# Graph network on one core: in the first layer all eight tiles of a round gathered by GpSimd, none looked up by TensorE

**Profiler page.** How to read it: one execution, slowest core, us unless ns; L and a number is a source line. 1 busy time by engine, 2 the same in 40 slices (tenths; PEclk the granted TensorE clock), 3 DMA queues, 4 the chain that set the end, 5 groups by cost and what they waited for, 6 DMA issues and landing times. The chain is left out here.

```text
span 11651.6 us, 198957 instructions
## 1 busy us (share of the span) xinstructions
PE 8274.5 (71%) x55867; PEld 6058.3 (52%) x55867; DVE 6117.9 (53%) x13945; ACT 5280.4 (45%) x8550; POOL 8556.0 (73%) x9018
## 2 busy tenths in 40 slices
PE   5778888888887666666666776766666666666666
PEld 4667777666665444444444444444444444444444
DVE  9988888778876333333444444433333333333333
ACT  0146666555554444444444444434444444444444
POOL 6767777777772777777777777767777777777776
PEclk9789999999998888888888888878888888888888
DMA  2322222222222333333344434432222223332332
GB/s 75 63 44 53 54 53 53 53 53 54 53 52 50 95 95 95 97 95 96 96 103 103 103 100 103 103 79 69 69 69 69 69 69 72 72 72 72 72 72 58
DMA packets 1363893, 866.26 MB, mean 74 GB/s; under 512 B 896223, under 2 KB 1049840, under 8 KB 1362557
## 3 DMA queue, kind: packets, MB, share of 16 engines
q1 hardware_dynamic: 960162, 583.07, 18.3%
q0 software_dynamic: 287776, 227.99, 12.0%
q10 hardware_dynamic: 115376, 49.25, 1.7%
HBM read 627.59 MB, written 247.78 MB: 75 GB/s over the span
## 5 line engine op out<-in xcount | busy, mean ns | idle before, releaser
L2053 POOL DMA_INDIRECT edge_blk_g<-sender_part,idx_all x6256 | 5904.9, 944 | 2140.4 <-issue 1905.4
L157 POOL DMA_INDIRECT gather_ring<-sender_x,idx_all x2422 | 2291.1, 946 | 775.3 <-issue 770.4
L2188 DVE RECIPROCAL edge_blk_rs<-edge_blk_sd 128x8 f32<-128x8 f32 x782 | 158.7, 203 | 4509.5 <-ACT edge_blk_sd L2134 4329.9
L2140 ACT ACTIVATE edge_blk_h<-edge_blk_hps,vecs 128x512 f32<-128x512 f32 x782 | 537.3, 687 | 3958.0 <-PE edge_blk_hps L2107 3958.0
L2107 PE MATMUL edge_blk_hps<-ident,edge_blk_g 128*128 128x128 f32 x6256 | 1066.9, 323 | 1427.6 <-DMA edge_blk_g<-sender_part,idx_all 1425.5
L2122 ACT ACT_TABLE_LOAD x1564 | 2006.6, 1283 | 60.1 <-ACTq L1151 31.9
L2107 PEld LDWEIGHTS edge_blk_hps<-ident,edge_blk_g 128*128 128x128 f32 x6256 | 920.0, 224 | 2080.6 <-DMA edge_blk_g<-sender_part,idx_all 2033.6
L2102 PE MATMUL edge_blk_hps<-edge_blk_oha,edge_blk_win 128*128 128x512 f32 x1564 | 1026.1, 742 | 465.1 <-DVE edge_blk_oha L2172 441.3
L2090 PEld LDWEIGHTS edge_blk_yps<-w_edge_blk,edge_blk_h 128*128 128x128 f32 x6256 | 1149.5, 258 | 41.7
L2090 PE MATMUL edge_blk_yps<-w_edge_blk,edge_blk_h 128*128 128x128 f32 x6256 | 1148.6, 345 | 0.0
L1714 ACT ACT_TABLE_LOAD x782 | 1003.3, 1283 | 33.6 <-PEq L95 19.6
(11 more groups left out here) (284 smaller groups left out, 12741.1 us busy)
## 6 DMA issues: line engine op xcount, KB each, us to landing
edge_blk_e<-edge_state SPq DMA_DIRECT2D x782, 256.0 KB
edge_state<-fl_e SPq DMA_DIRECT2D x391, 256.0 KB
edge_blk_g<-sender_part,idx_all POOLq DMA_INDIRECT x6256
edge_blk_dlb<-local_dst SPq DMA_DIRECT2D x1564, 64.0 KB
edge_state<-edge_blk_new SPq DMA_DIRECT2D x391, 256.0 KB
gather_ring<-sender_x,idx_all POOLq DMA_INDIRECT x2422
edge_blk_win<-receiver_part SPq DMA_DIRECT2D x1564, 16.0 KB
fl_attr<-attr_slots SPq DMA_DIRECT2D x391, 32.0 KB
```

The costliest lines, as they stand in the source:

```text
L157: pool.indirect_dma_start(out=gr[:, n % RING, ring_place(j), :], out_offset=None, in_=table, in_offset=bass.IndirectOffsetOnAxis(ap=idx_al ...
L2053: pool.indirect_dma_start(out=g[n % QUAD][:, i, 64 * c:64 * c + 64], out_offset=None, in_=ps_d, in_offset=bass.IndirectOffsetOnAxis(ap=idx ...
L2140: nc.scalar.activation(h[n.half][:, :], h_ps[n.half][:, :], ACT.Silu, bias=col("b0")).then_inc(h_ok, 1)
```

**Old kernel.**

- median of 3 runs: 11671.05 us (11668.16 to 11673.8)
- profiled execution, its time: 11653.44 us
- its span in the profile: 11651.6 us
- PE, DVE, ACT, POOL busy, share of the span: 71%, 53%, 45%, 73%
- idle time of POOL between its gathers in the two stages: 37.6 us, to 605.1 us
- first and last copy out of the ring (DVE): 632.2 and 3707.6 us
- first gather of the first edge step: 3749.9 us
- a gather of the edge steps, 6256 of them: 0.944 us busy, 0.305 us "issue"; DVE busy three to four tenths there
- a subtraction for the table's parts in `edge_lists` (DVE, 4 of them): 0.98 us

**Reference program.**

```python
h = relu(layernorm(x))
xs = h * clip(out_degree, 1)[:, None] ** -0.5       # the table "sender_x"
x = x + zeros.at[dst].add(xs[src]) * clip(in_degree, 1)[:, None] ** -0.5
n = ln(mlp(relu(layernorm(x)))); e = ln(mlp(edge_attr))     # edge and node encoders
for s in range(2):
    e = e + ln(mlp(concat(e, n[src], n[dst])))
    n = n + ln(mlp(concat(n, segment_sum(e, dst))))
out = x + mlp(n)
```

**Modification.** Every tile of a round is gathered. The looked-up tile and all that served it go: the key lists and their loads, the three bf16 parts of the table, `hot`, `look` and `select`. The ring keeps 64 rounds, now of eight tiles. The rounds gathered ahead become 46 (368 gathers, before 53 rounds and 371), those from the unscaled table 40 (320 gathers, before 315).

```diff
-EARLY = 45
-AHEAD = 53
-PER = 7
+EARLY = 40
+AHEAD = 46
...
 def gather_sender_x(pool, n, gr, idx_all, table, g_in):
...
-    for j in range(PER):
+    for j in range(8):
         pool.indirect_dma_start(
-            out=gr[:, n % RING, ring_place(j), :], out_offset=None, in_=table,
+            out=gr[:, n % RING, j, :], out_offset=None, in_=table,
...
-        gr = ring.enter_context(nc.sbuf_tensor("gather_ring", [P, RING, PER, X_DIM], F32))
-        x_parts = ring.enter_context(nc.sbuf_tensor("sender_x_parts", [P, 3, KEYS // P, TOPS * X_DIM], BF16))
+        gr = ring.enter_context(nc.sbuf_tensor("gather_ring", [P, RING, 8, X_DIM], F32))
... edge_lists, SyncE, a block of 16384 edges
-                    sp.dma_start(key_d.rearrange("(k t p) -> k t p", p=P, t=P)[at].rearrange(
-                        "a t p -> (a t) p"), key_h[:, :]).then_inc(lists_out, 16)
... edge_lists, ScalarE and VectorE
-                    nc.scalar.activation(key_h[:, :], s_key[:, :], ACT.Copy)
-                    v.tensor_scalar(s_key[:, :], srow[:, :], KEYS - 1, None, ALU.bitwise_and)
... edge_lists, VectorE: the factors of the early rounds
-                    for j in range(PER):
+                    for j in range(8):
...
-                def rest_of_table(i, half):
-                    dve.wait_ge(part_cut, 2 * i + half + 1)
-                    left = halves_of[half].rearrange("p c h d -> p (c h d)")
-                    v.tensor_tensor(left, left, x_parts[:, i, 2 * half:2 * half + 2, :].rearrange("p c m -> p (c m)"),
-                                    ALU.subtract).then_inc(part_left, 1)
... first_layer, SyncE
-                    sp.dma_start(low_key[n.b][:, :], key_v[bass.ds(n.n, 1), PER, :].broadcast_to([P, P])).then_inc(key_in[n.b], 16)
... first_layer, TensorE
-                    wait(pe, x_ok, n)
...
-                def look(n):
...
-                    for c in range(KEYS // P):
-                        for k in range(3):
-                            ins = nc.tensor.matmul(x_ps[:, 0:TOPS * X_DIM], low_hot[n.half][:, P * c:P * c + P], x_parts[:, k, c, :],
-                                                   start=c == 0 and k == 0, stop=c == KEYS // P - 1 and k == 2)
...
-                    wait(pe, oh_ok, n.back(2))
                     sums(n.back(4))
                     turn(n.back(4))
-                    look(n.back(2))
... first_layer, VectorE
-                    landed(dve, g_in, n, 16 * PER)
+                    landed(dve, g_in, n, 128)
                     held(dve, passed)
-                    v.tensor_copy(gx[n.b][:, :, :, D:D + X_DIM].rearrange("p i c d -> p (i c) d")[:, 0:PER, :],
+                    v.tensor_copy(gx[n.b][:, :, :, D:D + X_DIM].rearrange("p i c d -> p c i d"),
...
                 def body(n, i=None, j=None):
-                    select(n.back(3))
                     attr_copy(n)
                     one_hots(n.back(2))
-                    hot(n.back(1))
                     squares(n.back(2))
```

More of the change, by code:

```diff
@@ L11 @@
 BF16 = mybir.dt.bfloat16
-F16 = mybir.dt.float16
 I32 = mybir.dt.int32
@@ L58 @@
 LIST_BLOCKS = 3
-EARLY = 45
-AHEAD = 53
-PER = 7
-KEYS = 4 * P
-TOPS = -(-N_TABLE // KEYS)
+EARLY = 40
+AHEAD = 46
 LO_CUTS = [0, 22, 43, 64, 86, 107, 128]
@@ L144, in every_round @@
             body(n)
-def ring_place(j):
-    return 2 * (j % TILES) + j // TILES
 def gather_sender_x(pool, n, gr, idx_all, table, g_in):
     if n >= QUAD:
-        pool.wait_ge(g_in[n % QUAD], n // QUAD * (16 * PER))
-    for j in range(PER):
+        pool.wait_ge(g_in[n % QUAD], n // QUAD * 128)
+    for j in range(8):
         pool.indirect_dma_start(
-            out=gr[:, n % RING, ring_place(j), :], out_offset=None, in_=table,
+            out=gr[:, n % RING, j, :], out_offset=None, in_=table,
             in_offset=bass.IndirectOffsetOnAxis(ap=idx_all[:, 8 * n + j:8 * n + j + 1].bitcast(U32), axis=0),
@@ L211, in gnn_kernel @@
         local_d = dram("local_dst", (SLOTS,), BF16)
-        key_d = dram("src_low_keys", (SLOTS,), F16)
         digit_d = dram("src_high_digits", (LIST_BLOCKS * BLOCK_E // ROUND, ROUND), BF16)
@@ L476, in gnn_kernel @@
         ring = ctx.enter_context(ExitStack())
-        gr = ring.enter_context(nc.sbuf_tensor("gather_ring", [P, RING, PER, X_DIM], F32))
-        x_parts = ring.enter_context(nc.sbuf_tensor("sender_x_parts", [P, 3, KEYS // P, TOPS * X_DIM], BF16))
-        edge_lists(nc, src_d, dst_d, base_d, local_d, key_d, x_parts, digit_d, xh_d, xg_d, base_sb, deg, row_f, row_bf, part_f, ident, count_sb, agg,
+        gr = ring.enter_context(nc.sbuf_tensor("gather_ring", [P, RING, 8, X_DIM], F32))
+        edge_lists(nc, src_d, dst_d, base_d, local_d, digit_d, xh_d, xg_d, base_sb, deg, row_f, row_bf, part_f, ident, count_sb, agg,
                    idx_all, loc_all, gr, g_in, edge_attr, attr_d, s_at, weight_parts)
@@ L484, in gnn_kernel @@
         nodes = dict(nc=nc, buf=buf, agg=agg, vecs=vecs, ident=ident, eps_c=eps_c, one_bf=one_bf)
-        first_layer(nc, idx_all, loc_all, gr, g_in, take_ok, key_d, x_parts, part_f, buf, attr_d, xg_d, edge_d, base_sb, agg, enc_w0, w1["edge_enc"], parts_of("edge_enc"), one_bf, sum_g, ident,
+        first_layer(nc, idx_all, loc_all, gr, g_in, take_ok, attr_d, xg_d, edge_d, base_sb, agg, enc_w0, w1["edge_enc"], parts_of("edge_enc"), one_bf, sum_g, ident,
                     row_f, vecs, eps_c, count_sb, raw, s_at, dict(
@@ L709, in _, with edge_lists @@
                         place(t, False)
-def edge_lists(nc, src_d, dst_d, base_d, local_d, key_d, x_parts, digit_d, xh_d, xg_d, base_sb, deg, row_f, row_bf, part_f, ident, count_sb, agg, idx_all, loc_all,
+def edge_lists(nc, src_d, dst_d, base_d, local_d, digit_d, xh_d, xg_d, base_sb, deg, row_f, row_bf, part_f, ident, count_sb, agg, idx_all, loc_all,
                gr, g_in, edge_attr, attr_d, s_at, weight_parts):
@@ L732, in edge_lists @@
         s_hi = sb("s_hi", [P, P], I32)
-        s_key = sb("s_key", [P, P], I32)
-        key_h = sb("key_h", [P, P], F16)
         n_lo, n_hi = len(LO_CUTS) - 1, len(HI_CUTS) - 1
@@ L741, in edge_lists @@
         high_c = sb("high_c", [P, LIST_BLOCKS, P], BF16)
-        hx = x_parts[:, :, :, :].rearrange("p k c m -> p (k c m)")[:, 0:2 * P * X_DIM].bitcast(F32).rearrange("p (q d) -> p q d", d=X_DIM)
+        hx = sb("hx", [P, P, X_DIM])
         rs, left = sb("rs", [P, P]), sb("left", [P, P])
@@ L745, in edge_lists @@
         hi_bc = [sb(f"hi_bc{i}", [P, ROUND], BF16) for i in range(3)]
-        lo_i, lo_e, fac = sb("lo_i", [P, EARLY * 8], I32), sb("lo_e", [P, EARLY * 8]), sb("fac", [P, EARLY * PER])
+        lo_i, lo_e, fac = sb("lo_i", [P, EARLY * 8], I32), sb("lo_e", [P, EARLY * 8]), sb("fac", [P, EARLY * 8])
         unsummed = sb("unsummed", [P, 2, 8, P], BF16)
@@ L759, in edge_lists @@
         passed, agg_zero = sem("passed"), sem("agg_zero")
-        stage_ok, table_in, part_cut, part_left = (sem(k) for k in ("stage_ok", "table_in", "part_cut", "part_left"))
-        halves_of = [one_lo[i][:, 0:2 * 2 * TOPS * X_DIM].bitcast(F32).rearrange("p (c h d) -> p c h d", c=2, d=X_DIM) for i in range(2)]
         split_ok, digits_out, hx_in, most_ok, root_ok, inverse_ok, rows_ok, rows_out, part_step, parts_ok, hot_ok, z_ok, picked_ok, lo_step, scaled, srow_ok = (
@@ L837, in _ @@
                     spread(r)
-                sp.wait_ge(lists_out, blocks * 32)
+                sp.wait_ge(lists_out, blocks * 16)
                 held(sp, passed)
@@ L847, in body @@
                         act.wait_ge(tr_done, k)
-                        act.wait_ge(lists_out, k * 32)
+                        act.wait_ge(lists_out, k * 16)
                     else:
                         act.wait_ge(zero_ok, 3)
-                    act.wait_ge(digits, k + 1)
-                    nc.scalar.activation(key_h[:, :], s_key[:, :], ACT.Copy)
                     nc.scalar.activation(local_f[:, :], drow[:, :], ACT.Identity, bias=minus_base[:, bass.ds(k, 1)]).then_inc(rows_f, 1)
@@ L903, in _ @@
                 v = nc.vector
-                v.memset(idx_all[:, FAST_BLOCKS * P:], 0)
                 v.memset(zeros[:, :], 0.0).then_inc(zero_ok, 1)
@@ L935, in body @@
                     dve.wait_ge(rows_in, k * 32 + 32)
-                    if later(k):
-                        dve.wait_ge(rows_f, k)
-                    v.tensor_scalar(s_key[:, :], srow[:, :], KEYS - 1, None, ALU.bitwise_and)
                     v.tensor_scalar(s_lo[:, :], srow[:, :], 127, None, ALU.bitwise_and)
@@ L962, in _ @@
                 dve.wait_ge(deg_ok, 1)
-                v.memset(halves_of[1][:, :, N_TABLE // KEYS:, :], 0.0).then_inc(stage_ok, 1)
                 v.tensor_copy(deg[0:NHI, :], d_ps[0:NHI, 0:P]).then_inc(zero_ok, 1)
@@ L999, in pick @@
                         dve.wait_ge(picked_ok, r - 1)
-                    for j in range(PER):
-                        at, to = 8 * r + j, PER * r + ring_place(j)
+                    for j in range(8):
+                        at = 8 * r + j
```

(75 more changed lines are left out.)

**Forecast.** Before, rounds at 7.1 us and gathers were close in pace; after, gathers bind the first layer. From 595 us, 2760 gathers (3450 us) and a 45 us tail start the next stage 340 us later: 12,010 us, range 11,975 to 12,045.

**Outcome.** The edit cost 2.8% of the run time.

| | before | after |
|---|---|---|
| median of 8 runs | 11667.91 us (11661.65 to 11673.8) | 11996.67 us (11995.42 to 11998.01) |
| profiled execution, its time | 11653.44 us | 11993.41 us |
| its span in the profile | 11651.6 us | 11991.6 us |
| PE, DVE, ACT, POOL busy | 71%, 53%, 45%, 73% | 67%, 44%, 44%, 75% |

The changed kernel takes 1.0282 times the time of the kernel before (95% interval 1.0271 to 1.0293), 329 us more.

The account below looks back on a forecast made before the run.

Parts of the forecast that it names:

- The bound of the kernel before: First layer before the change: rounds at 7.1 us, later ones slower; seven gathers cost 8.75 us, but 53 rounds gathered ahead.
- The price of a gather and the sum: First layer: 2760 gathers at 1.25 us take 3450 us, last near 4045 us; next stage near 4090 us, 340 us later.
- The boundary of the two stages: Ahead of the first layer: VectorE saves some 10 us, so the boundary moves from 605.1 us to near 595 us.
- The rounds alone: First layer without the look-up: rounds left to themselves would need about 5 us, 7.1 less 2.2.
- The copy out of the ring: In each round of the first layer: the copy was to grow by an eighth.
- Bound by gathers throughout the first layer: Changed first layer: eight gathers cost 10.0 us a round and set the pace throughout; the other engines' freed time becomes waiting.
- The way to the other side: First layer: VectorE stops holding GpSimd back, gathers about 1.0 us, rounds end near 3600 us, kernel 11,580 us; faster 0.02.

**Why the prediction was right.**

The main cause: in the first layer an indirect gather costs GpSimd 1.25 us, whether VectorE is busy for 89% of the time or for 45%, and the change adds 394 of them behind the point where the first layer starts, 488 us. 142 us of it went into the time for which GpSimd had been done ahead of the rounds when the layer ended, and 8 us came back before the layer started. The rest, 338 us, moved the end. With the look-up kept and the eighth gather added (40 early rounds and 46 ahead, as in the changed kernel) the kernel took 11991.5 us, against 11996.7 us for the whole change and 11667.9 us before.

**The bound of the kernel before** (rounds at 7.1 us and more, gathers at 8.75 us but far ahead): right. With six gathers a round in place of seven and the look-up kept it took 11662.0 us, the same time; with seven gathers and no look-up 11560.4 us, 107 us less. In the trace of before no round waited for a gather. So it was the round's own work, the look-up included, that ended its first layer. A reader who took GpSimd for the bound, for its 76% of busy time from 1000 to 2000 us or for 8.75 us against 7.1 us, would have forecast about 480 us of loss (an estimate: 394 gathers of 1.25 us less 10 us at the boundary).

**The price of a gather and the sum**: right. Forecast were 2760 gathers in 3450 us; they took 3444 us. The last gather was put near 4045 us and started at 4041.3; the next stage near 4090 us and started at 4087.9. The stage moved by 338.0 us where 340 were forecast, and the span grew by 340.0 us.

**The boundary of the two stages** (VectorE saves some 10 us ahead of the first layer, so its gathers start near 595 us): the saving was right, but not all of it arrived. VectorE finished there 10.3 us earlier. By its busy times the key digits (25 of 0.22 us) and the four subtractions (0.98 us each) make 9.4 us of that, and the scale factors for the rows gathered early, five more of 0.42 us, and the one-hots for them, five fewer of 0.54 us, nearly cancel. The gathers started only 8.0 us earlier, since the barrier then held VectorE for 3.8 us, 2.5 us more than before. That wait was 1.3 us with seven or four gathers a round in the changed kernel, and also with the look-up kept and eight gathers. So it came of GpSimd, which had stood idle there for 37.6 us before: with eight gathers a round, each slower in this stage than before, it was now about as late as VectorE. The prediction did not count with that. With the look-up kept, eight gathers and 280 factors in place of 315 the start lay 13.4 us before that of the kernel before, so the number of factors matters there as much as the look-up.

**The rounds alone** (about 5 us, from 7.1 less the look-up's 2.2): about a tenth too long, with no effect on the time. While they worked off the lead the rounds took 4.3 to 4.6 us, and ScalarE, TensorE and VectorE were then busy for 282, 272 and 274 of 290 us. The subtraction does not tell which engine limits next; ScalarE was the fullest, with two table loads of 1.28 us a round, but no run separates the three. With four gathers a round the rounds took 5.0 us each over the whole layer, node work included. The copy out of the ring was to grow by an eighth; it grew from 112 to 128 elements, a seventh, and took 228 ns in place of 254.

**Bound by gathers throughout the first layer**: true of GpSimd, which waited for no other engine in it. The rounds themselves did not wait for gathers until 1032 us, when the lead that began as 46 rounds was used up, and went at 10 us a round from then on. This takes nothing off the end.

**The way to the other side** (VectorE, half idle, stops holding GpSimd back, a gather falls to about 1.0 us, the kernel takes 11,580 us): did not happen. From 1000 to 1500 us VectorE fell from 443 to 236 us of work and GpSimd issued 401 gathers as before. The Trainium skill, "SBUF — State Buffer", section "SBUF: two separate sides", warns that a VectorE instruction in a two-port mode locks GpSimd out of writing its descriptors. In the first layer the trace does not show such a stall to win back: 0.945 us a gather with VectorE busy for 89% of the time from 1000 to 2000 us, 0.943 us with 45%. The price of this way was also worked out wrongly: 2760 gathers of 1.0 us from 595 us on end near 3355 us, and with the tail of 45 us the kernel would take about 11,320 us (an estimate); 11,580 us belongs to a gather of about 1.1 us.

**The time**: 11996.67 us, 13 us under the 12010 forecast and within its range. 3 us of it lie in the median of before, 11671.05 us in three runs and 11667.91 us in eight. The rest is chance, a matter of which execution the profile caught: before, it was 14.5 us faster than the median, after, only 3.3 us, so the traces' difference of 340 us overstates that of the medians, 328.8 us, by 11 us.

**What to carry to other kernels.**

Where one engine fills a deep ring and others empty it, compare the two paces, and then look at how long the filling engine has been done when the stage ends: this slack (188 us here, 47 of them a tail that stays) is paid first when work moves to it, and all beyond it is paid in full. Work taken off the other engines is worth nothing from then on, and a change of both sides can be priced side by side: here taking the look-up away gained 107 us, until the gathers became the bound, and the gather that replaced it cost 436 us. With the look-up GpSimd was done 142 us too early, without it the rounds had time to spare. Whether two looked-up tiles a round would be faster than one was not tried.

**What the runs showed of the hardware.**

- The granted clock of TensorE fell from 1.00 to 0.75 (from 1000 to 1500 us), so from the full 2.4 GHz to a mix with 1.2 GHz, once it had to wait in every round: 353 us in 105 rounds from 1000 to 2000 us, 3.4 us in a round of 10. The matmuls of the receiver sums took 333 ns there, and 249 ns from 700 to 990 us. By the Trainium skill, "TensorE: Matmul & The Clock Gate", section "Part 1: The HAM clock gate (the "warmup" mystery)", the clock follows how busy TensorE has been; the trace agrees. It cost no time that shows: with the look-up kept and eight gathers the clock was 0.98 from 1000 to 2000 us, and that kernel's 5 us less lie in the earlier start of its first layer (591.7 against 597.1 us).
- How far a kernel's runs scatter went with its bound. The kernels whose first layer went at the pace of the rounds spread over 12 us (before, 8 runs) and 17 us (six gathers, 10 runs); those bound by gathers over 2.6 us (after, 8 runs), 2.3 us and 4.0 us (4 runs each). No run tested why.
- The gathers issued early, while VectorE builds wide bf16 one-hots, were slower than the later ones: a median of 1.095 us against 0.944 us. From 100 to 400 us, with VectorE 99% busy in both, their mean was 1.12 to 1.13 us before and 1.24 to 1.26 us after, although both gather from the same table into a ring of 64 rounds. It does not go with the number of gathers a round: with the look-up kept, gathers into the ring took 1.11 to 1.13 us with six and with eight a round, and without it 1.24 us with seven. The idle time at the boundary, 37.6 us before and 8.2 us after, took up all but some 2 us of that difference. Its cause stays open.
